# A later residual load on SyncE and later FFN transposes at a row's turn, in a transformer block on one core

**Profiler page.** How to read it: one execution, slowest core, us unless ns; L and a number is a source line. 1 busy time by engine, 2 the same in 40 slices (tenths; PEclk the granted TensorE clock), 3 DMA queues, 4 the chain that set the end, 5 groups by cost and what they waited for, 6 DMA issues and landing times.

```text
span 3357.3 us, 74259 instructions
## 1 busy us (share of the span) xinstructions
PE 3038.2 (90%) x21796; PEld 2491.1 (74%) x21796; DVE 2508.5 (75%) x5094; ACT 1927.8 (57%) x4735; POOL 1734.9 (52%) x1932
## 2 busy tenths in 40 slices
PE   4999899998999899998999989999899998999976
PEld 3777677877777777776777777777777877777765
DVE  5666778787777867778677777778767787777787
ACT  3666565655666555665665555665555655665531
POOL 4555555564555554555455464555555564555531
PEclk7999899999999999999999999999999999999987
DMA  7434443433333433333433334333343333433300
GB/s 256 107 104 110 112 110 95 103 105 99 104 91 92 127 95 99 97 94 103 120 97 87 99 97 116 100 91 100 99 109 93 104 104 103 107 94 89 83 2 13
DMA packets 218918, 336.53 MB, mean 100 GB/s; under 512 B 55552, under 2 KB 96512, under 8 KB 218496
## 3 DMA queue, kind: packets, MB, share of 16 engines
q1 hardware_dynamic: 218496, 331.58, 36.3%
HBM read 105.92 MB, written 24.12 MB: 39 GB/s over the span
## 4 chain that ended last, share of the span: by engine, by line
PE 44%; DVE 28%; SPq 14%; issue 8%; DMA 4%; ACT 2%; POOL 1%; DVEq 0%; ACTq 0%; POOLq 0%
PE ps L817 8%; PE ps L692 7%; PE ps L800 7%; PE ps L694 6%; PE ps L693 6%; DVE rot L1091 6%; DVE nmax L1125 5%; SPq L547 4%; SPq L546 4%; SPq L545 4%; PE ps L784 4%; PE ps L785 4%; DVE qtmp L1050 2%; DVE qtmp L1054 2%; DVE h L1054 1%
## 5 line engine op out<-in xcount | busy, mean ns | idle before, releaser
L1309 POOL TENSOR_SCALAR arena<-arena,rinv 128x128 f32<-128x128 f32 (+7 forms) x1024 | 798.3, 780 | 1428.9 <-DVE rinv L1133 1428.0
L949 ACT ACTIVATE arena<-ps,nmax 128x128 f32<-128x128 f32 (+7 forms) x1024 | 767.5, 750 | 683.9 <-DVE nmax L1125 676.2
L1125 DVE TENSOR_REDUCE nmax<-ps 128x1 f32<-128x128 f32 (+7 forms) x1024 | 762.8, 746 | 397.7 <-PE ps L787 380.3
L974 ACT COPY arena<-ps 128x512 f32<-128x512 f32 (+3 forms) x1536 | 694.8, 485 | 445.8 <-PE ps L800 305.7
L800 PE MATMUL ps<-identf,arena 128*128 128x128 f32 x4608 | 688.5, 277 | 10.8 <-ACT arena L974 7.1
L784 PE MATMUL ps<-kh,qs 128*128 128x384 f32 (+5 forms) x1536 | 559.5, 365 | 103.0 <-ACT arena L949 60.7
L817 PE MATMUL ps<-arena,v 128*64 128x256 f32 (+1 forms) x5120 | 556.2, 364 | 0.1
L785 PE MATMUL ps<-kl,qs 128*128 128x384 f32 (+5 forms) x1536 | 528.5, 345 | 0.0
L800 PEld LDWEIGHTS ps<-identf,arena 128*128 128x128 f32 x4608 | 501.9, 143 | 13.6 <-POOL arena L1309 8.1
L817 PEld LDWEIGHTS ps<-arena,v 128*64 128x64 f32 x5120 | 346.0, 137 | 188.9 <-issue 34.2
L784 PEld LDWEIGHTS ps<-kh,qs 128*128 128x128 f32 x1536 | 296.0, 193 | 151.5 <-issue 106.3
(11 more groups left out here) (324 smaller groups left out, 5931.4 us busy)
## 6 DMA issues: line engine op xcount, KB each, us to landing
qs<-rot SPq DMA_DIRECT2D x1024, 64.0 KB, 2.0
kh<-rot SPq DMA_DIRECT2D x1024, 64.0 KB, 2.0
kl<-rot SPq DMA_DIRECT2D x1024, 64.0 KB, 2.0
w_in<-win_split SPq DMA_DIRECT2D x63, 512.0 KB, 3.8
w_v<-wv_split SPq DMA_DIRECT2D x32, 512.0 KB, 3.5
w_out<-wout_split SPq DMA_DIRECT2D x32, 512.0 KB, 3.6
resid<-in_x SPq DMA_DIRECT2D x8, 1024.0 KB, 5.7
mid<-resid SPq DMA_DIRECT2D x28, 256.0 KB, 3.4
```

The source lines that it names most:

```text
L949: act.activation(prob(u, 0, w).rearrange("p (c k) -> p c k", k=chunk), src, ACT.Exp, bias=nmax[:, u % STATS:u % STATS + 1], scale=1.0, acc ...
L974: act.copy(pt_dst(u, j0, nj), ps[:, 4 + tg % 2, 0:nj * P].rearrange("p (j q) -> p j q", q=P)).then_inc(pt_ok, 1)
L1125: dve.tensor_reduce(nmax[:, u % STATS:u % STATS + 1], ps[:, b0:b0 + w // chunk, 0:chunk], axis=AX.XY, op=ALU.max, negate=True).then_inc(ma ...
L1309: pool.tensor_scalar(pr, pr, rinv[:, u % STATS:u % STATS + 1], 1.0, ALU.mult, ALU.mult).then_inc(prob_ok, 1)
```

**Old kernel.**

- median time: 3355.28 us
- profiled execution, time / span: 3359.43 / 3357.3 us
- TensorE matmul busy (PE): 3038.2 us, 90%
- VectorE busy (DVE): 2508.5 us, 75%
- ScalarE busy (ACT): 1927.8 us, 57%
- GpSimd busy (POOL): 1734.9 us, 52%
- mean granted TensorE clock: 0.971 of full speed
- chain that ended last: PE 44%, DVE 28%, SPq 14%, issue 8%, DMA 4%, ACT 2%
- placements: 3 x 1024 DMAs of 64 KB
- `resid<-in_x`: 8 DMAs of 1024 KB, 5.7 us to landing

**Task.**

```python
x = L0_attn_x                                   # (8, 1024, 256) f32
x = x + attn(layernorm(x), W_in, b_in, W_out, b_out)
x = x + ffn(layernorm(x), w_gate, w_up, w_down)

def attn(x, W_in, b_in, W_out, b_out):          # per row b
    proj = x @ W_in.T + b_in                    # q, k, v: 16 heads of 64 each
    q, k = rope(q), rope(k)
    att = softmax(causal(q @ k.T / 8))
    return (att @ v).reshape(T, 1024) @ W_out.T + b_out

def ffn(x, w_gate, w_up, w_down):               # fp4(a): blocks of 16, scale = max|a| / 6
    h = silu(fp4(x) @ fp4(w_gate).T) * (fp4(x) @ fp4(w_up).T)
    return fp4(h) @ fp4(w_down).T
```

**Modification.** SyncE no longer reloads the residual buffer at the end of a row's last step. It does so in the first step of the next row, behind the placements of the second half, and waits there for the stores of parts 1 to 3; the loop over the last row's first three steps is unrolled, so that the step's number is a constant. In a row's last step, the first FFN tile's pieces from its second transposes on (two groups of transposes and the down projection) come one slot later on all engines, and with them TensorE's wait for the last layernorm part.

```diff
@@ loops @@
-            with eng.Fori(0, G - 1) as g:
+            for g in range(G - 1):
                 one(Step(B - 1, g, True, False), Step(B - 1, g + 1, True, False))
             one(Step(B - 1, G - 1, True, True, final=True), None)
@@ ffn_tiles @@
             if s.ffn:
                 for m in range(2):
-                    yield streams[m], s.nf, slot - FFN0[m]
+                    at = slot - FFN0[m]
+                    if m == 0 and s.turn and at >= HT_SLOT[0]:
+                        at = at - 1 if at > HT_SLOT[0] else HT_SLOT[0] - 1
+                    yield streams[m], s.nf, at
@@ SyncE, one step @@
                         table_load(half)
+                if s.ffn and s.g == 0:
+                    for c in range(1, 4):
+                        sp.wait_ge(mid_out[c], 16 * s.b)
+                    settle(sp)
+                    resid_load(s.b)
                 if s.weights:
                     fw_start(2 * s.g + 1)
@@ SyncE, end of the step @@
                 if s.last:
                     mid_store(s, 3)
-                    for c in range(1, 4):
-                        sp.wait_ge(mid_out[c], 16 * (s.b + 1))
-                    settle(sp)
-                    resid_load((s.b + 1) % B)
@@ TensorE, ffn @@
-                if s.turn and s.ffn and slot == FFN0[0] + HT_SLOT[0]:
+                if s.turn and s.ffn and slot == FFN0[0] + HT_SLOT[0] + 1:
                     pe.wait_ge(ln_lo, LN_CHUNKS * (s.b + 2))
```

**After the run.** Run time went down by 1.2%.

The kernel after takes 3317.32 us (median of four runs, 3316.11 to 3319.41), against 3357.04 us for the kernel before beside it. The ratio is 0.988, with a 95% interval of 0.9858 to 0.9902: 39.7 us faster. The profiled execution took 3316.11 us.

The account below looks back on a forecast made before the run. TensorE, busy for 90% of the span, was taken to bound the kernel; 3355 - 10 (SyncE's part) - 12 (wait for VectorE) = 3333 us. It predicted 3334 us, range 3322 to 3348 us.

Parts of the forecast that it names:

- the wait of 18.1 us for VectorE: TensorE before the FFN transposes, awaiting VectorE's last layernorm part: 18.1 us over six turns, up to 3.2 us each.
- the 14.9 us for placements and projection weights at the turns: TensorE's waits at row turns for SyncE's placements and the first projection weights, without the 20.2 us at the kernel's start.
- 12 us for the stall: At the turns, 12 of TensorE's 18.1 us wait for VectorE won, as a query/key projection runs meanwhile.
- 10 us for SyncE's part: At the turns, 10 of 14.9 us won by taking about 3.8 us per turn out of SyncE's queue.
- VectorE's maxima: VectorE's maxima for the following slots stand behind the layernorm part, so some of the 18.1 us comes back.
- SyncE's wait of 3.69 us for its last store: Behind the projection, SyncE waits 3.69 us for the row's last-quarter store before issuing the residual load.
- the 5.08 us at the loop's end: After issuing the residual load, SyncE spends 5.08 us awaiting nothing before starting the next step's 24 placements.
- one turn, in which the placements began 2.1 us behind the rotation: GpSimd's rotation ends at 1247.8 us, placements start at 1249.8, so about 2 us per turn is real gain.
- Unrolling the last row: In the last row, unrolling saves two loop ends, worth at most 1 us.
- The way to the other side: 1 MB load before value weights and later FFN tile cost some 2 us more than won: about 3369 us; slower 0.04.

Follow-up runs that it names:

- the FFN half alone: Kernel before with only the later FFN pieces and TensorE's later wait; residual load and last-row loop unchanged: 3335.25 us, ratio 0.9932.
- the SyncE half alone: Kernel before with only the later residual load, its store waits moved along, and the unrolled last row: 3341.22 us, ratio 0.9952.

**Why the prediction was right in its direction and too small.**

**The main cause.** The time fell by 39.7 us (3357.0 to 3317.3 us) through two separate gains. Moving TensorE's wait for VectorE's last layernorm part one slot later, with the FFN pieces behind it, gave 22.7 us when done alone (3335.25 against 3357.90 us, an interval of some 14 to 31 us). Moving SyncE's residual load behind the next step's placements, with the last row unrolled, gave 16.7 us alone (3341.22 us, some 10 to 22 us). Within these intervals the two make up the whole.

**Where TensorE stood still: right.** The prediction named the wait of 18.1 us for VectorE and the 14.9 us for placements and projection weights at the turns. After the change the first is gone from TensorE's waits and 1.7 us are left of the second.

**The clock: the step that failed.** The prediction subtracted the idle time that it expected TensorE to win, 12 us for the stall and 10 us for SyncE's part, and put the change of TensorE's busy time at nothing, without a reason. The idle terms came out near: idle time fell by 12.7 us with the FFN half alone, by 11.4 us with the SyncE half alone, and by 20.5 us with both, against 22 us. (Three kernels that took the same time, the one before, the one with the last row unrolled and the one with the FFN pieces moved but not the wait, had 317.0 to 321.4 us of it, so these are good to a few us.) What was missing is busy time: 22.5 us less of it in the two profiled executions for the same 21796 matmuls, about 19 us by the medians. The turn steps show it: where the stall was, they were granted 0.95 to 0.98 of the full rate of 2.4 GHz in 29 of 36 cases (six profiled kernels with the stall, six such steps each), which means that part of the step ran at 1.2 GHz; without the stall, in 1 of 12. The fall need not follow at once: in one turn step of the kernel before the stall ended at 1174.7 us, the clock stayed at the full rate until 1193 us, through 18 us in which TensorE was busy for 91%, and stood at half of it from 1194 to 1196 us. The six turn steps together became 27.6 us shorter, 17.0 us of it idle and 10.6 us busy. The Trainium skill's page "TensorE: Matmul & The Clock Gate", in its Part 1, says that the clock follows how busy TensorE has been recently, so that idle time can also be paid for in slower matmuls after it. The trace agrees in that, 10.6 us beside 17.0 us, though 7 of the 36 steps with the stall kept the full clock. Why the clock fell in some of these steps and not in the others is not settled.

**How much of the stall for VectorE is won: near, for another reason.** The prediction took 12 of 18.1 us, as VectorE's maxima were to fall behind and cost some of it again. In the turn steps they did not: in the one turn step that had the full clock in both kernels, the step went from 107.0 to 103.8 us, by 3.2 us, with a stall of 3.10 us, and over the six turn steps 17.0 us of idle time went. With the FFN half alone the turn steps lost 15.3 us of idle time and the steps behind them 1.0 us, while the other steps had 3.5 us more; one profiled execution does not show whether those 3.5 us are more than chance. That the 12 us fit is in part luck. That the later slot of the wait gives the gain, and not the new place of the down projection, is shown by the kernel with the FFN pieces moved and the wait left: 3353.24 us, ratio 0.9992.

**Why SyncE came late: half right.** The prediction put it down to SyncE's wait of 3.69 us for its last store and took the 5.08 us at the loop's end as fixed. Both are in the queue ahead of the placements, but the 5.08 us are not fixed. With the wait left in place and only the load moved, the kernel took 3338.99 us (ratio 0.9945), all of the gain. The 1 MB load was issued just ahead of the loop's end: SyncE took 5.1 us from its branch to its next instruction, and 2.5 us with the load moved away. With the load still ahead of the placements, but behind the loop's end, the kernel took 3340.79 us (ratio 0.9952) and SyncE passed the end in 2.4 to 2.7 us. So the load's transfer beside the placements costs nothing that shows, and the wait costs nothing once the load is out of the way. No run took out the wait with the load left ahead of the loop's end; as the placements began 2.1 to 5.4 us late, that might have won much of the same time. It is the sum of the two that came late.

**What makes the loop's end long.** The trace has the DMAs that fetch instructions. At 20 loop ends with the 1 MB load just issued, the last such packet started 2.8 to 3.9 us behind SyncE's branch; at ten with no data moving, 0.9 to 1.3 us. SyncE's next instruction followed 1.3 to 1.4 us after the packet's end in the first case and 0.9 to 1.3 us in the second. Where the loop ends and its branch is not taken, SyncE issued its first placement 0.3 us behind the branch, though the load had just been issued. The Trainium skill's page "Runtime: NRT & Kernel Launch", under "Instruction fetch mechanics", says that a taken branch to code that isn't held forces a DMA fetch before execution goes on. The trace agrees: the fetch comes late while the megabyte moves. By what rule the two share the DMA engines is not shown.

**How much SyncE's part is worth: idle time near, the whole too small.** The prediction read one turn, in which the placements began 2.1 us behind the rotation that they need. At the five turns with a loop's end they began 2.1 to 5.4 us behind it, and after the change 0.1 us. So nearly all of the 14.9 us of waits went, not 10; some came back as other short waits, and the idle time fell by 11.4 us, near the 10 that were forecast. The rest of the 16.7 us is again busy time, 7.5 us less of it in the profiled executions. Unrolling the last row was rightly taken as next to nothing: alone it gave 3355.68 us, ratio 0.9992.

**The way to the other side did not come.** The load between the second placements and the value weights held nothing up: neither TensorE nor VectorE shows a wait for it.

**What to carry to other kernels.**

Ahead of a loop's end, leave no large transfer that was just issued: in this kernel the engine's next instruction came some 2 to 3 us later for it, and what it issued next came late. A short stall of a busy TensorE is worth its own length, and often more, as steps with a stall were mostly granted a lower clock; look at busy time as well as idle time in the step, and add a term for it to the sum. Read such a gap at every turn and not at one, and before a wait is called the cause, ask what the engine would have waited for next.

**What was not expected of the hardware.**

A loop's end costs the other engines time too. In the kernel before, from the branch to the next instruction, GpSimd took 2.5 to 4.0 us, VectorE 2.8 to 3.4 us and ScalarE 2.5 to 2.9 us. With SyncE early, the chain of waits of the kernel with the load late and the wait kept goes through GpSimd's loop end instead, which holds back the rotation that the placements wait for:

```profile
1232.42 0.03 POOLq L317
...
1232.53 4.42 issue
1236.95 0.08 POOLq L317
```

In the kernel after, GpSimd took 3.1 to 4.4 us and SyncE 4.0 to 4.3 us for it at these turns. SyncE's are longer there than the 2.5 to 2.8 us with its wait kept. Without the wait it reaches the branch 0.5 us behind the issue of the 256 KB store and 1.2 us behind that of 512 KB of weights (1227.0 against 1226.48 and 1225.79 us at one turn), and 0.74 MB of data move within the gap. The last instruction packet starts 2.4 to 2.8 us behind the branch there, between the 0.9 to 1.3 us with nothing moving and the 2.8 to 3.9 us with the 1 MB load; that the data are the reason was not tried by itself.
